# A causal attention and MLP kernel on 8 cores: middle parts cast by ScalarE, fetches by slot, shorter quantisation, new planner constants

### What is the reference?

```python
def _layernorm(x):                       # the two outer ones have no gain or bias
    return (x - mean(x)) / sqrt(var(x) + 1e-5)

# attention with 16 heads of 16, low-rank factors U, V for each projection
a = ln1(x)
Q, K, V = a @ q_U @ q_V + q_b, a @ k_U @ k_V + k_b, a @ v_U @ v_V + v_b   # per head
attn = softmax(where(causal, Q K^T / 4, -1e9))
h = x + (attn @ V) @ out_U @ out_V + out_b
mlp = gelu(ln2(h) @ fc1_U @ fc1_V + fc1_b) @ fc2_U @ fc2_V + fc2_b
x2 = _layernorm(x + h + mlp)
# layer with quantised operands
x_q = float8_e4m3fn(float32(bfloat16(x2)) / s_in)
k_q = float8_e4m3fn(float32(kernel) / s_k)
y = bfloat16((x_q @ k_q) * (s_in * s_k)) + bias
out = _layernorm(x2 + y)
```

### What was edited?

Seven things change. The middle part of queries and keys is cast by ScalarE, not VectorE. The fetches of queries (`w` 0) and keys (`w` 1) are steps of their own, each behind its own write. `ln3_apply` writes the bfloat16 copy `yb` directly, and a separate step `x2_keep`, on GpSimd, writes the float32 `x2`. The quantisation has three passes on VectorE instead of five and two in `quant_p` instead of three; out-of-range values are found by a maximum for each row afterwards (`quant_flag`), and its zero or not-a-number is added to the row's mean ahead of the last norm (`mean_flag`). Adds of epsilon to an even count of variances are made as two, the last element alone. GpSimd's constants wait for the first four applies. The planner has new ranks and durations, a rule for steps that keep VectorE and GpSimd apart (`PORT`), and a hop for each pair of engines.

```diff
@@ -125,22 +125,22 @@
-MAX_LEAD = (18.328, -7.518, 141.635, -70.234)
-RANK_FIRST = -3223.05
-RANK_SCORES = (-162.587, -236.865, -118.78, -188.115)
-RANK_VALUES = (-123.659, 101.079, -85.074, 69.721)
-RANK_CHAIN, RANK_NORM = 1055.949, -301.852
-RANK_FETCH = (-13.082, -1254.305)
-MLP_LATE = (-36.909, 2099.1, 237.1, -205.852)
-MLP_LAG = (-1298.683, 296.641, 1212.096, -205.645)
-MLP_STEP = 117.176
-RANK_QK = ((1483.5, -2734.581), (1964.002, -1957.457))
-RANK_V = (992.645, 2244.169)
-RANK_FOLD = (-514.407, 3260.431)
-RANK_X1, RANK_FOLD_O, RANK_FFN_W = 5352.981, -1917.157, 5636.507
-PATIENCE = {"pe": 26.942, "act": 101.46, "dve": 408.023}
-
-POOL_ROUNDS = (0, 1, 2)
+MAX_LEAD = (31.568, -92.186, 148.196, -83.247)
+RANK_FIRST = -1458.318
+RANK_SCORES = (-237.942, -125.103, -70.261, -254.505)
+RANK_VALUES = (-80.677, -14.52, 128.072, 148.18)
+RANK_CHAIN, RANK_NORM = 452.139, -90.513
+RANK_FETCH = (-1667.659, -1009.466)
+MLP_LATE = (719.777, 1770.51, 232.55, -79.797)
+MLP_LAG = (-2213.378, 182.197, 1361.694, 25.888)
+MLP_STEP = 129.258
+RANK_QK = ((1712.649, -3454.085), (-1196.7, -679.839))
+RANK_V = (4126.974, 1563.097)
+RANK_FOLD = (1700.893, 2641.812)
+RANK_X1, RANK_FOLD_O, RANK_FFN_W = 4700.056, -774.894, 4827.544
+PATIENCE = {"pe": 13.2, "act": 95.417, "dve": 3.503}
+
+POOL_ROUNDS, POOL_KEEPS = (0, 1, 2), (0, 1, 2, 3)
 F2_PARTS = 8
 A_RING, S_RING = 3, 2
 TRASH = 2
...
@@ -150,9 +150,12 @@
 START_WARM = 56
-HOP, PE_TAIL, DMA, TABLE = 110, 160, 2300, 1300
+HOP, TABLE = 130, 1300
+PORT = {"dve": ("ln1_apply", "ln2_apply", "ln3_apply", "ln4_apply", "x2_keep", "quant", "ffn_w", "ffn_sum", "max_join", "quant_p"),
+        "pool": ("qk.lo", "add_biases", "residual", "quant_p", "x2_keep")}
+HOPS = {("act", "pe"): 250, ("dve", "pe"): 215, ("pool", "pe"): 290, ("pe", "act"): 212, ("pe", "dve"): 250, ("pe", "pool"): 300}
 ARRIVE = {"x0": 8000, "q0": 10300, "k0": 12300, "q1": 14300, "k1": 16300, "v": 20200, "x1": 22000, "row": 23000, "ffn": 23600, "out": 24600}
-TRANSFER = {"place": (1500, 2200), "fetch": (3900, 3000), "max_place": (2100, 1650)}
+TRANSFER = {"place": (1800, 2200), "fetch": (2100, 3000), "max_place": (2100, 1900)}
 TILING = 97
 WINDOW, WARMS, COOLS = 3413, 0.8, 0.3
...
@@ -194,16 +199,19 @@
             for w in range(2):
                 a, rank = (hf, f, w), RANK_QK[hf][f]
                 step("qk", a, "pe", 1740, rank, [("fold_t.out", (w, f)), ("x1_t.out", (hf, C - 1))], "px")
-                step("qk.hi", a, "act", 600, rank, [("qk", a)] + [("written", (0, f))] * hf)
+                step("qk.hi", a, "act", 600, rank, [("qk", a)] + [("written", (0, f, w))] * hf)
                 k = len(pending["qk.hi"])
-                step("qk.rest", a, "dve", 1230, rank, [("qk.hi", a)] + ([pending["qk.lo"][k - 3]] if k > 2 else []))
-                step("qk.lo", a, "pool", 1200, rank, [("qk.rest", a)])
+                step("qk.rest", a, "dve", 620, rank, [("qk.hi", a)] + ([pending["qk.lo"][k - 3]] if k > 2 else []))
+                step("qk.mid", a, "act", 520, rank, [("qk.rest", a)])
+                step("qk.lo", a, "pool", 1200, rank, [("qk.mid", a)])
             for w in range(2):
                 step("place", (hf, f, w), "sp", 450, rank, [("qk.lo", (hf, f, w))])
-            info[("written", (hf, f))] = ("dma", 0, 0, [("place", (hf, f, 1))], None)
+                info[("written", (hf, f, w))] = ("dma", 0, 0, [("place", (hf, f, w))], None)
             for g in range(f * G // 2, (f + 1) * G // 2):
-                step("fetch", (hf, g), "sp", 2770, rank + RANK_FETCH[hf], [("written", (hf, f))] + [("max_place", (g // 2,))] * hf)
-                info[("placed", (hf, g))] = ("dma", 0, 0, [("fetch", (hf, g))], None)
+                for w in range(2):
+                    step("fetch", (hf, g, w), "sp", 1385, rank + RANK_FETCH[hf], [("written", (hf, f, w))] + [("max_place", (g // 2,))] * hf)
+                    if w:
+                        info[("placed", (hf, g))] = ("dma", 0, 0, [("fetch", (hf, g, w))], None)
         for pr in range(hf * TH // 2, (hf + 1) * TH // 2):
             step("v", (pr,), "pe", 1740, RANK_V[hf], [("fold_t.out", (2, 1)), ("x1_t.out", (hf, C - 1))], "px")
             step("v.out", (pr,), "dve", 660, RANK_V[hf], [("v", (pr,)), "row"])
...
@@ -295,21 +303,23 @@
             step("fc2_v", (c, pr), "pe", 430 * len(pair), r + 13 * MLP_STEP, [("fc2_u.out", (c,))], "px")
             step("fc2_v.out", (c, pr), "dve", 80 + 270 * len(pair), r + 13 * MLP_STEP, [("fc2_v", (c, pr)), ("residual", (c,))])
         r += MLP_LATE[c]
-        norm(3, ts, c, r + 14 * MLP_STEP, lambda t: [("fc2_v.out", pair_of(t))])
-        for part in range(5):
-            step("quant", (c, part), "dve", 80 + 135 * n + 60 * (part == 1), r + 15 * MLP_STEP,
-                 [("ln3_apply", (ts[-1],))] + behind("ffn_sum", last_pair) + [("quant_p", (c, 0))] * (part == 4))
-        eng, ns = ("pool", 640) if c in POOL_ROUNDS else ("dve", 400)
-        step("quant_p", (c, 0), eng, 2 * ns * n + 140, r + 15 * MLP_STEP, [("quant", (c, 3))] + [("quant_p", (c - 1, 1))] * (c > 0))
-        step("quant_p", (c, 1), eng, ns * n, r + 16 * MLP_STEP, [("quant", (c, 4))] + behind("zq_t", C - 1))
+        norm(3, ts, c, r + 14 * MLP_STEP, lambda t: [("fc2_v.out", pair_of(t))], behind("ffn_sum", last_pair))
+        for t in ts:
+            step("x2_keep", (t,), "pool" if c in POOL_KEEPS else "dve", 820 if c in POOL_KEEPS else 330, r + 18 * MLP_STEP, [("ln3_pow", (c,))])
+        for part in range(3):
+            step("quant", (c, part), "dve", 130 + 133 * n + 60 * (part == 0), r + 15 * MLP_STEP, [("ln3_apply", (ts[-1],))])
+        eng, ns = ("pool", 640) if c in POOL_ROUNDS else ("dve", 330)
+        step("quant_p", (c, 0), eng, ns * n + 70, r + 15 * MLP_STEP, [("quant", (c, 2))])
+        step("quant_p", (c, 1), eng, ns * n + 70, r + 16 * MLP_STEP, [("quant_p", (c, 0))] + behind("zq_t", C - 1) + behind("quant_flag"))
+        step("quant_flag", (c,), "dve", 80 + 340 * n, r + 18 * MLP_STEP, [("quant_p", (c, 1))])
         for ch in range(C):
-            step("zq_t", (c, ch), "pe", 60 * n, r + 17 * MLP_STEP, [("quant_p", (c, 1))], "px")
+            step("zq_t", (c, ch), "pe", 56 * n + 90, r + 17 * MLP_STEP, [("quant_p", (c, 1))], "px")
             step("zq_t.out", (c, ch), "act", 60 + 0.84 * w, r + 17 * MLP_STEP, [("zq_t", (c, ch))] + behind("ffn", last_pair))
         for pr, pair in enumerate(pairs(c)):
             k = len(pair)
             step("ffn", (c, pr), "pe", 220 * k, r + 18 * MLP_STEP, [("zq_t.out", (c, C - 1)), ("ffn_w", (7,))], "px")
             step("ffn.out", (c, pr), "act", 140 + 215 * k, r + 18 * MLP_STEP, [("ffn", (c, pr))] + behind("ffn_sum", last_pair))
-            step("ffn_sum", (c, pr), "dve", 160 + 540 * k, r + 18 * MLP_STEP, [("ffn.out", (c, pr))])
+            step("ffn_sum", (c, pr), "dve", 160 + 540 * k, r + 18 * MLP_STEP, [("ffn.out", (c, pr)), ("x2_keep", (pair[-1],))])
         norm(4, ts, c, r + 19 * MLP_STEP, lambda t: [("ffn_sum", pair_of(t))])
         step("store", (c,), "sp", 500, r + 20 * MLP_STEP, [("ln4_apply", (ts[-1],))])
...
@@ -345,6 +355,8 @@
                 times.append(seen(user, engine))
         if entry[0] == "exp" and gelus % F:
             return None
+        if entry[0] in PORT.get(engine, ()):
+            times.append(held["dve" if engine == "pool" else "pool"])
         return None if None in times else max([free[engine], *times])
     def keep(begin, end):
...
@@ -610,22 +626,33 @@
                 if stage in stages:
                     stages[stage](*a)
+        def keep_x2(eng):
+
+            def f(t):
+                c = chunk_of(t)
+                if (eng is nc.gpsimd) != (c in POOL_KEEPS):
+                    return
+                need(eng, ln[3]["rstd"], c + 1)
+                need(eng, x2t_pe, (c + 1) * C)
+                eng.tensor_scalar(x2[:, in_buffer(t), :], h_sb[:, t, :], mv[3][:, t, 0:1], rstd[3][:, t:t + 1],
+                                  ALU.subtract, ALU.mult).then_inc(x2_ok, 1)
+            return f
+
         def quant_p(eng):
             def f(c, part):
                 if (eng is nc.gpsimd) != (c in POOL_ROUNDS):
                     return
-                q_v, q_m, q_t, q_n = quant_mem(c)
+                q_v, q_m, q_t, _ = quant_mem(c)
                 if part == 0:
-                    need(eng, quant_v, c * 5 + 4)
-                    need(eng, quant_p_ok, c * 3)
+                    need(eng, quant_v, c * 3 + 3)
+                    need(eng, quant_p_ok, c * 2)
                     eng.tensor_tensor(q_t, q_v, q_m, ALU.add).then_inc(quant_p_ok, 1)
-                    need(eng, quant_p_ok, c * 3 + 1)
-                    eng.tensor_tensor(q_t, q_t, q_m, ALU.subtract).then_inc(quant_p_ok, 1)
                 else:
-                    need(eng, quant_v, c * 5 + 5)
+                    need(eng, quant_p_ok, c * 2 + 1)
                     need(eng, zt_pe, before("zq_t", c, C - 1))
```

(104 more changed lines are left out.)

17 lines of the change are left out of this document (9 added, 8 removed).

### Where does the old version spend its time?

How to read it: one execution, slowest core, us unless ns; L and a number is a source line. 1 busy time by engine, 2 the same in 40 slices (tenths; PEclk the granted TensorE clock), 3 DMA queues, 4 the chain that set the end, 5 groups by cost and what they waited for, 6 DMA issues and landing times.

```text
span 253.9 us, 6708 instructions; the slowest of 8 cores (249.8 to 253.9 us)
## 1 busy us (share of the span) xinstructions
PE 235.6 (93%) x2391; PEld 152.1 (60%) x2391; DVE 181.5 (71%) x555; ACT 138.7 (55%) x299; POOL 80.8 (32%) x148
## 2 busy tenths in 40 slices
PE   7999969999799999998999999899999989998970
PEld 7854754764354444574644346468777667887960
DVE  6727869988769888949889817995787800365884
ACT  0253222207367785746865627676988878772520
POOL 8945301688501001105030310295203010236322
PEclk9999999999979999999999999999999999999997
DMA  5995699977261500000000000000000020000002
GB/s 160 258 269 183 152 188 191 182 160 188 79 208 35 209 4 0 1 4 1 3 0 1 4 1 2 3 3 3 0 4 4 3 83 3 3 4 1 3 0 84
DMA packets 8145, 17.02 MB, mean 67 GB/s; under 512 B 1584, under 2 KB 5136, under 8 KB 7888
## 3 DMA queue, kind: packets, MB, share of 16 engines
q1 hardware_dynamic: 7968, 16.59, 25.2%
q10 hardware_dynamic: 144, 0.01, 0.0%
HBM read 12.30 MB, written 4.19 MB: 65 GB/s over the span
## 4 chain that ended last, share of the span: by engine, by line
PE 65%; DVE 11%; SPq 6%; issue 6%; DMA 5%; POOL 5%; ACT 1%; POOLq 0%; DVEq 0%
PE bank L985 11%; PE bank L964 11%; PE bank L1003 11%; PE bank L903 5%; PE bank L887 5%; SPq L663 5%; PE bank L939 4%; PE bank L1053 4%; PE bank L1047 4%; PE bank L1021 4%; DMA slots<-scratch 3%; PE bank L988 2%; POOL rstd L717 2%; SPq L671 2%; DVE early_u L1148 2%
## 5 line engine op out<-in xcount | busy, mean ns | idle before, releaser
L816 ACT ACTIVATE probs<-bank 128x512 f32<-128x512 f32 (+3 forms) x172 | 83.6, 525 | 36.3 <-PE bank L988 25.4
L1184 DVE CUSTOM_DVE_ANT_0 trash<-bank,mask 128x128 bf16<-128x128 f32 (+3 forms) x128 | 58.9, 485 | 13.5 <-PE bank L964 13.2
L985 PE MATMUL bank<-slots 112*128 112x128 bf16 (+3 forms) x400 | 56.8, 245 | 2.5 <-DMA slots<-m_rows 2.0
L964 PE MATMUL bank<-slots 112*128 112x512 bf16 (+1 forms) x192 | 51.7, 331 | 3.9 <-DMA slots<-scratch 2.1
L1181 DVE TENSOR_REDUCE mx<-bank 128x1 f32<-128x512 f32 x64 | 44.0, 688 | 11.6 <-PE bank L964 11.4
L985 PEld LDWEIGHTS bank<-slots 112*128 112x128 bf16 x400 | 30.6, 97 | 24.8 <-ACT probs L816 14.1
L1003 PE MATMUL bank<-probs,vs 128*17 128x128 f32 (+3 forms) x800 | 40.0, 323 | 0.0
L964 PEld LDWEIGHTS bank<-slots 112*128 112x128 bf16 x192 | 17.4, 98 | 27.7 <-issue 7.9
L757 POOL TENSOR_SCALAR m_part<-mx 128x4 bf16<-128x4 f32 (+2 forms) x16 | 4.0, 250 | 82.7 <-DVE mx L1192 63.3
L887 PE MATMUL bank<-warm_zero 128*128 128x128 bf16 x403 | 28.4, 227 | 1.6 <-DVE bank L1080 1.6
L887 PEld LDWEIGHTS bank<-warm_zero 128*128 128x128 bf16 x403 | 25.8, 102 | 3.7 <-DVE bank L1080 1.6
(11 more groups left out here) (115 smaller groups left out, 324.1 us busy)
## 6 DMA issues: line engine op xcount, KB each, us to landing
scratch<-early_p SPq DMA_DIRECT2D x8, 384.0 KB, 5.3
slots<-scratch SPq DMA_DIRECT2D x16, 192.0 KB, 3.5
slots<-scratch SPq DMA_DIRECT2D x16, 128.0 KB, 4.3
fc_w<-fc SPq DMA_DIRECT2D x1, 1280.0 KB, 5.5
x<-hidden SPq DMA_DIRECT2D x2, 512.0 KB, 10.3
slots<-scratch SPq DMA_DIRECT2D x16, 64.0 KB, 3.9
early_u<-q_fold SPq DMA_DIRECT2D x2, 432.0 KB, 8.2
early_u<-k_fold SPq DMA_DIRECT2D x2, 432.0 KB, 9.4
```

Source lines behind the costliest of these rows:

```text
L816: act.activation(p[:, u * at_once:(u + 1) * at_once, lo:w], ps[:, :, lo:w], ACT.Exp, scale=SCALE).then_inc(exp_done, 1)
L964: pe.matmul(dst[:, 0:k1 - k0], queries(slice(0, KM), g * HG + hh, i * P, P), keys(slice(0, KM), g * HG + hh, k0, k1 - k0), start=True, sto ...
L985: last = pe.matmul(dst[:, k * w + lo:(k + 1) * w], keys(slice(0, KM), h, j * P, P), queries(slice(0, KM), h, q0 + lo, w - lo), start=True, ...
L1184: dve.tensor_tensor_reduce(trash[:, k % TRASH, 0:w], a[:, 0:w], mask[:, HALF - w:HALF], 1.0, 3.0 * NEG, ALU.add, ALU.max, dst).then_inc(ro ...
```

### How fast was the old version?

| | before |
|---|---|
| median of 3 runs | 253.83 us |
| all runs | 253.83, 255.99, 253.77 us |
| the profiled execution | 255.75 us |
| its span, slowest core | 253.9 us |
| spans of the cores | 249.8 to 253.9 us |
| mean granted clock of the cores | 0.988 to 0.996 |

### What happened to the run time?

The kernel now needs 0.66% less time.

| | before | after |
|---|---|---|
| median, runs | 255.05 us, 20 | 253.59 us, 20 |
| lowest to highest | 253.77 to 257.04 us | 252.02 to 256.62 us |
| ratio to before, 95% interval | | 0.9934 (0.991 to 0.9958) |
| profiled execution, its span | 255.75, 253.9 us | 255.7, 253.9 us |
| spans of the cores in it | 249.8 to 253.9 us | 248.4 to 253.9 us |

The change is worth 0.7% by the ratio, 1.5 us by the medians. The three runs known at the prediction had a median of 253.83 us; the 20 runs on both sides have the higher one above. The kernel of before was measured again beside every group of experiments, and each ratio is to those runs: 256.58 us beside the first four, 255.45 us beside the last two.

A forecast was written before the change was run, and what follows sets the result against it. TensorE was taken to bound the kernel between about 70 and 217 us, leaving gains at the two ends: 1.2 us at the front, 2.1 at the end and 0.5 for order, 3.8 in all, giving 250.0 us, range 246.8 to 253.9.

The forecast's parts named there:

- the front: Query and key chain: fetched apart, three issues instead of six remain after the second write; up to 1.8 us, counted 1.2.
- the end: Last chunk, where VectorE and GpSimd alternate: shorter quantisation, GpSimd's pass and variance add, less the flag; 2.1 us gained.
- the order: Whole kernel: a better order of steps from the new ranks gains 0.5 us.
- GpSimd's pass at the end: Ahead of the last chunk's power: GpSimd's second pass over 512 columns (1.27 us) goes, gaining 1.3 us.
- The cast: Front chain: the cast on ScalarE takes eight casts off VectorE but adds a change of engine, costing 0.2 us.
- Cast and multiply of the last chunk: Last quantisation: the cast (0.30 us) and the not-a-number multiply of the same size leave the chain, gaining 0.6 us.
- The flag: Flag work on VectorE mostly hides behind TensorE and ScalarE; charged 0.3 us at the end.
- The two-element variance add: At the end, the add that lasted 0.73 us gives about 0.5 us if odd counts pass freely.
- The slower outcome: Kept x2 copies on GpSimd hold VectorE in every chunk, TensorE idles some 3 us mid-kernel: about 257 us; over 1% slower 0.11.

The follow-up runs named there:

- the first four: Changed kernel with old quantisation in all chunks (262.41 us), order of before (259.47 us), fetches behind both writes (254.11 us), middle part cast by VectorE (254.95 us).
- the last two: Changed kernel with the old quantisation in the last chunk alone (254.22 us), and without 23 fillers ahead of the first row maximum (253.41 us).

### Why was the prediction wrong in size?

The prediction was 250.0 us, 3.8 us under the known median, as a sum of 1.2 at the front, 2.1 at the end and 0.5 for the order. Measured were 1.5 us (253.59 against 255.05 us, ratio 0.9934, interval 0.991 to 0.9958). The direction was right, and most of the gain is at the end, where the largest part of it was expected. The main term that failed is the front (0.1 us for 1.2); behind it come GpSimd's pass at the end (0.5 for 1.3) and the order (nothing for 0.5).

**The main cause of what was measured** is the shorter quantisation at the end of the kernel. From the last values product to the end it went from 31.3 to 29.8 us, 1.5 of the 1.9 us that a core without a clock fall gained. The table cuts this stretch at the same events in five traces (us, medians of the eight cores; fc2_u is the MLP's last but one product, zq the quantised operand):

| | before | changed | old quantisation in all chunks, new order | new parts, order of before | old quantisation in the last chunk only |
|---|---|---|---|---|---|
| last values product to last product of fc2_u | 16.27 | 15.79 | 16.94 | 15.54 | 15.79 |
| from there to the last apply of the third norm | 3.92 | 3.57 | 3.93 | 3.62 | 3.57 |
| from there until zq is written | 3.95 | 2.45 | 3.56 | 4.20 | 3.49 |
| from there to the end | 7.18 | 7.99 | 8.23 | 8.58 | 7.36 |
| all | 31.3 | 29.8 | 32.7 | 31.9 | 30.2 |

In the first two lines the short form is quicker in either order, and the long form slower in either: these 0.5 and 0.35 us go with the quantisation of the earlier chunks, not with the ranks. The last chunk's own passes are the 1.0 us of the third line that comes back when they alone are put back; behind zq they cost some 0.5 us, so they are worth 0.5 us net. The whole kernel needs both, form and order: with all of the old quantisation in the new order it took 262.41 us, and with the new parts in the old order 259.47 us, both over the 256.58 us of the kernel of before beside them.

**The front, expected 1.2 us, gave 0.1 us up to the first row maximum.** The step that failed: with queries and keys fetched apart, three issues instead of six remain after the second write, which was booked as up to 1.8 us off the stretch and counted as 1.2. The data did land earlier, the last of the first group's transfers 23.3 us after the first fold product against 24.3 before (medians of the cores). But on most cores TensorE is not waiting for it: its list has value products, the transposes of the second half and fillers ahead of the first row maximum, and reaches it after 24.5 us by itself. With the fetches tied to both writes again, in the same order, the data landed after 24.3 us, TensorE waited for it on one of eight cores (0.61 us), the stretch lasted 24.5 to 25.0 us on the other cores without a fall, and the kernel took 254.11 us, ratio 0.9886 to before (0.9842 to 0.9931), no worse than the 0.9934 of the change. Nor were the fillers to blame: without 23 of them the maxima began about 1 us earlier, TensorE then waited 0.86 us for ScalarE, and the first scores came no sooner. The chain of waits had named write, issue and transfer (3.51, 0.55 and 6.58 us), but it was that of the slowest core, on which TensorE waited 2.09 us for the fetch and the stretch took 26.9 us. Two more cores of that trace waited 1.60 and 0.48 us; on the other five the stretch took 24.6 or 24.7 us, and on core 4 the chain there ran through TensorE's own products and VectorE, with no fetch in it. The term was read off a core that was held by its fetches, as three of eight were. That such waits are gone from the changed kernel's trace, and nearly from the one with joined fetches, may be a gain for the slowest core; with one trace for each it is not shown.

**The cast was mis-signed.** It was booked as 0.2 us lost in the chain. With the cast back on VectorE the stretch from the first row maximum to the first values product got 0.8 us longer on all eight cores, 27.4 against 26.6. There VectorE goes through row maxima without a gap, so a cast taken off it is time off the stretch. But in the sum this is not to be seen: from the first row maximum to the last values product a core took 184.4 us before and 184.3 after. The new order gave back what the cast brought; the 0.5 us hoped for from the order are not there.

**The end, expected 2.1 us, gave 1.5.** Four terms were booked.

GpSimd's second pass over 512 columns ahead of the last chunk's power, 1.3 us: it gave 0.5. The power began 7.86 us after the last values product before and 7.40 us with the change, and 7.91 us when the old quantisation was put back. The pass was not all on the way: it ran beside the out-projection, and the sum of x and the row (L744 before, L771 after), which needs both, waited only 0.8 us longer for GpSimd than for VectorE's row. Before, VectorE's row and GpSimd of core 4:

```profile
226.23 0.42 DVE L1210 TENSOR_TENSOR early_x<-bank,early_x 128x256 f32<-128x256 f32 x1 [1.41 <-PE bank L1021]
```

```profile
226.24 1.27 POOL L624 TENSOR_TENSOR early_u<-early_u 128x512 f32<-128x512 f32 x1
227.47 0.73 POOL L744 TENSOR_TENSOR x<-x,early_x 128x256 f32<-128x256 f32 x1
```

After the change GpSimd waits for the row (core 3):

```profile
226.04 0.73 POOL L771 TENSOR_TENSOR x<-x,early_x 128x256 f32<-128x256 f32 x1 [0.42 <-DVE early_x L1244]
```

Cast and multiply of the last chunk, 0.6 us: the passes gave 1.0, and the apply, no longer held by GpSimd (0.81, now 0.42 us), another 0.4 that was not in the sum. The flag, 0.3 us: with its multiply and the addition to the mean it cost 0.5 to 0.6.

The two-element variance add, "about 0.5 if odd counts pass freely": odd counts do not. Here is the first fence VectorE, the second GpSimd of core 3 in the changed kernel:

```profile
25.32 1.00 DVE L1172 TENSOR_SCALAR var_eps<-mv 128x3 f32<-128x3 f32 x2
```

```profile
25.09 1.15 POOL L753 TENSOR_TENSOR early_p<-qk_rest,early_p 128x512 bf16<-128x512 f32 x1 [1.32 <-ACT early_p L829]
```

The add of three variances began at 25.32 us and, with the one of a single element behind it, was through only when GpSimd's subtraction ended at 26.24 us: three elements are held as four were (0.95 us for the longer of the two, against 0.94 before). At the end, where two elements are now two adds of one, the pair took 0.21 us instead of 0.72. But this is not what made the stretch there 0.35 us shorter: with the old quantisation put back in all chunks the pair took 0.2 us as well, but another apply beside it was held by GpSimd (0.75 us), and the stretch was 3.93 us as before.

**The slowest of eight cores.** A core without a clock fall gained 1.9 us, the medians of the slowest cores 1.5. Not in the sum at all was that the time is the slowest core's, and that the granted clock falls on some. In the profiled run of before two of eight cores fell to 1.2 GHz for 3.4 us ahead of the last 10 us, in that of the changed kernel four did, one of them twice; in the latter each fall made its stretch 1.5 to 1.7 us longer (157.6 to 159.3 us, 24.5 to 26.1 us). In each of the eight profiles the slowest core was one with a fall. Yet this did not eat up the gain: the slowest core was 1.7 us over the median core in the 20 runs of the changed kernel, at the median, and 2.05 us in the 24 runs of the kernel of before beside the experiments. Whether the new order brings more falls than the old is not settled: near 202 us they came on three of eight cores of the changed kernel, on one of eight without the fillers, and on none of 24 with the fetches joined, the cast moved or the last chunk's quantisation put back, in the same order there.

The slower outcome named beside the forecast, kept copies on GpSimd that hold VectorE and a TensorE idle for 3 us in the middle, showed in small only: beside the first chunk's four kept copies (4.95 us on GpSimd) three applies of VectorE took 1.48 us, against 1.05 in the run without copies, and TensorE idled 3.8 us between the first and the last values product, not more than the 3.8 to 5.5 of before.

### What carries over to other kernels?

Before a shortened transfer is counted, look at what the waiting engine does up to its first use of the data: where its list is full, the transfer isn't the limit, and a run with the old waits in the same order shows it. Look at it on every core, as three of eight were held here and five were not. A pass that leaves an engine's list is worth only the time by which that engine was later than the other input of its next step (here 0.5 of 1.3 us). Where an order is planned for given durations, whole kernels don't price parts and order one without the other. Stretches between fixed events, core by core, do so in part: without a wait for a transfer or a fall of the clock they repeat to 0.1 us up to the last stage, where the medians over slowest cores leave a ratio open by 0.2 to 0.5% either way. In a metric that is the slowest of eight, ask what befalls the worst core.

### What did the runs show of the hardware?

GpSimd can hold even a very small instruction of VectorE. In the eight traces every variance add of two, three or four elements that began while one of GpSimd's `TENSOR_TENSOR` instructions ran, 128 in all, ended with that one to within 0.06 us, the longest after 1.39 us. An add of one element was not held. With the old quantisation put back in all chunks, on all eight cores, it took 0.15 us beside a GpSimd pass that ran on for 0.5 us more; VectorE and GpSimd of core 0:

```profile
245.72 0.15 DVE L1185 TENSOR_SCALAR var_eps<-mv 128x1 f32<-128x1 f32 x1
```

```profile
245.67 0.72 POOL L668 TENSOR_TENSOR zq<-early_u 128x256 bf16<-128x256 f32 x1 [0.27 <-DVE early_u L1284]
```

In the kernel of before an add of two elements lasted 0.72 us beside a pass of that size (core 4, 237.91 us). A sum with two inputs is held too. The sum of x2 and y over 512 columns (L1292) took 1.10 us instead of the 0.69 that the same sum took in the trace of before. VectorE of core 3 of the changed kernel, and GpSimd:

```profile
234.29 1.10 DVE L1292 TENSOR_TENSOR early_x<-early_u,yb 128x512 f32<-128x512 f32 x1
```

```profile
234.02 0.83 POOL L650 TENSOR_TENSOR early_u<-early_u 128x256 f32<-128x256 f32 x1 [0.23 <-DVE early_u L1266]
```

It began at 234.29 us while GpSimd's first pass ran (to 234.85 us), and its next began before the sum ended. The Trainium skill, "GPSIMD Engine Reference", section Specifications, says that GpSimd's interfaces to SBUF are shared with VectorE, with contention for instructions in a two-port mode or with two inputs in SBUF. The trace agrees for this sum, with its two inputs: 1.10 against 0.69 us.

On some cores the granted clock fell after TensorE had stood idle. On core 1 of the changed kernel the first query fold landed late:

```profile
12.28 0.64 PE L943 MATMUL bank<-early_u 96*32 96x256 f32 x8 [1.78 <-DMA early_u<-q_fold]
```

TensorE had waited 1.78 us, and from 13.6 us it ran at 1.2 GHz for 3.4 us, so that the first row maximum came 26.1 us after the first fold instead of 24.5. It fell on core 2 too, after a wait of 1.72 us, and not on core 7 after 1.44 us; in the run without the 23 fillers core 3 waited 2.85 us and its clock did not fall ahead of the last 10 us. So the wait alone does not decide it. On core 4 TensorE had idled 0.21 and 0.78 us shortly before the clock fell at 202.1 us; on core 0, with the same products and gaps, it did not fall.

```profile
201.54 0.65 PE L1085 MATMUL bank<-early_u,fc_w 128*128 128x256 f32 x2
...
202.33 1.17 PE L1085 MATMUL bank<-early_u,fc_w 128*128 128x256 f32 x2
```

Here a pair of fc2_u products takes 0.65 us ahead of the fall and 1.17 us in it.
